# Cross-attention with a low-rank mixture: one load moved behind sixteen gathers on SyncE's queue, and four small steps moved later on GpSimd, ScalarE and VectorE

**Profile.** One profiled execution on the slowest core, in us unless ns is written; L12 is line 12 of the kernel. 1 busy time (PEld: TensorE's weight loads), 2 busy tenths in 40 slices (PEclk: granted clock), 3 DMA queues, 4 the chain that ended last, 5 costly groups with the idle time before them and its releaser, 6 DMA issues.

```text
span 1720.3 us, 22223 instructions
## 1 busy us (share of the span) xinstructions
PE 1567.6 (91%) x6496; PEld 1158.5 (67%) x6496; DVE 993.3 (58%) x1290; ACT 764.7 (44%) x1222; POOL 715.5 (42%) x523
## 2 busy tenths in 40 slices
PE   5988888898888888888975999999999999999999
PEld 3656565565655666665653777787878778787877
DVE  7788788888788877878872643332323233332312
ACT  5666667676666766666653411212121221212120
POOL 3778778787777878787852000000000000000000
PEclk9999999999999999999997999999999999999999
DMA  5889898988889888888877312040212112030202
GB/s 175 253 258 284 244 284 248 281 268 265 271 255 282 251 282 243 283 254 272 258 241 225 111 58 90 9 138 0 98 49 80 66 41 105 0 112 34 98 1 74
DMA packets 128155, 294.22 MB, mean 171 GB/s; under 512 B 34432, under 2 KB 39552, under 8 KB 128128
## 3 DMA queue, kind: packets, MB, share of 16 engines
q1 hardware_dynamic: 128128, 293.87, 54.7%
HBM read 125.87 MB, written 33.69 MB: 93 GB/s over the span
## 4 chain that ended last, share of the span: by engine, by line
PE 47%; SPq 39%; issue 6%; DMA 5%; DVE 1%; POOL 1%; ACT 1%; ACTq 0%; POOLq 0%
SPq L223 32%; PE scores L928 20%; PE scores L971 10%; PE attended L989 10%; PE spare L1008 2%; DMA gains<-gain 2%; DMA x_res<-in_x 1%; SPq L234 1%; DMA pt<-pb 1%; SPq L239 1%; SPq L229 1%; PE scores L943 1%; PE scores L946 1%; SPq L201 1%; SPq L215 1%
## 5 line engine op out<-in xcount | busy, mean ns | idle before, releaser
L342 POOL TENSOR_TENSOR pt_lo<-pt,pt_hi 128x512 fp32r<-128x512 f32 (+1 forms) x256 | 399.4, 1561 | 173.9 <-ACT pt_hi L411 173.3
L418 ACT ACTIVATE probs<-scores,neg_max 128x1024 f32<-128x1024 f32 x256 | 284.5, 1111 | 205.7 <-DVE neg_max L571 205.5
L571 DVE TENSOR_REDUCE neg_max<-scores 128x1 f32<-128x1024 f32 x256 | 311.8, 1218 | 104.2 <-PE scores L517 103.5
L580 DVE STREAM_TRANSPOSE pb<-probs 128x1024 f32<-128x1024 f32 x256 | 316.3, 1236 | 43.7 <-DMA pt<-pb 43.6
L853 POOL TENSOR_TENSOR rstd<-var_eps,minus_half 128x1 f32<-128x1 f32 x28 | 17.2, 614 | 609.3 <-DVE var_eps L1054 609.3
L517 PE MATMUL scores<-k_hi,q_hi 128*128 128x512 f32 x512 | 236.6, 543 | 23.2 <-ACT probs L418 14.0
L539 PE MATMUL attended<-pt_hi,v_hi 128*128 128x512 f32 x320 | 140.5, 439 | 123.5 <-POOL pt_lo L342 123.4
L411 ACT ACTIVATE pt_hi<-pt 128x512 fp32r<-128x512 f32 (+1 forms) x256 | 186.6, 729 | 93.9 <-DMA pt<-pb 86.1
L928 PE MATMUL scores<-nt_hi,w_hi 128*128 128x512 f32 x512 | 200.8, 392 | 2.5 <-DVE w_lo L1079 2.5
L872 ACT ACTIVATE hidden<-scores,b_col 128x512 f32<-128x512 f32 x64 | 44.2, 690 | 351.0 <-PE scores L928 351.0
L928 PE MATMUL scores<-nt_lo,w_hi 128*128 128x512 f32 x512 | 200.2, 391 | 0.0
(11 more groups left out here) (95 smaller groups left out, 2640.5 us busy)
## 6 DMA issues: line engine op xcount, KB each, us to landing
pt<-pb SPq DMA_DIRECT2D x1024, 128.0 KB, 2.7
x_raw<-in_x SPq DMA_DIRECT2D x32, 512.0 KB, 7.2
k_raw<-in_ctx SPq DMA_DIRECT2D x32, 512.0 KB, 4.8
gain_row<-gains SPq DMA_DIRECT2D x64, 256.0 KB, 4.4
x_res<-in_x SPq DMA_DIRECT2D x32, 512.0 KB, 6.9
x<-x_out SPq DMA_DIRECT2D x64, 256.0 KB, 4.5
first_n<-x SPq DMA_DIRECT2D x32, 512.0 KB, 3.5
result<-x SPq DMA_DIRECT2D x64, 256.0 KB, 3.7
```

The lines of the kernel that those rows point to most:

```text
L342: nc.gpsimd.tensor_tensor(pt_lo[2 * parity + half][:, :, keys, :], pt[2 * parity + half][:, :, keys, :], as_f32(hi[half][q][:]), ALU.subtr ...
L418: nc.scalar.activation(probs[j % 2][:], scores[j % 2][:], ACT.Exp, bias=neg_max[:, j:j + 1], accum_out=row_sum[b][:, j:j + 1]).then_inc(s_ ...
L571: nc.vector.tensor_reduce(neg_max[:, j:j + 1], scores[j % 2][:], AX_X, ALU.max, negate=True).then_inc(s_max, 1)
L580: nc.vector.transpose(pb[half][:, :, j % HALF, :], probs[j % 2][:]).then_inc(s_blocks, 1)
```

**Old kernel.**

- median of three runs: 1729.07 us (1722.16 to 1736.42)
- the profiled execution: 1722.16 us, of which the span is 1720.3 us
- TensorE busy: 1567.6 us (91%)
- VectorE busy: 993.3 us (58%)
- ScalarE busy: 764.7 us (44%)
- GpSimd busy: 715.5 us (42%)
- 16 DMA engines, hardware queue: 54.7% of the span, 293.87 MB

**Task.**

```python
x = x + xattn(layernorm(x), ctx, ctx, gamma)      # 8 heads per batch, q from x, k and v from ctx
    # qk = einsum('bhdq,bhdl->bhql', q, k) / sqrt(128);  sm = softmax(qk)
    # ret = einsum('bhql,bhdl->bhdq', sm, v)
x = x + ffn(layernorm(x), U, V, W1, b1, W2, b2)   # 8 experts of rank 64, mixed by a softmax
```

**Modification.** No operation is added or taken away. SyncE's slot issues `gather(h, half 0)` and `spread_gain(h - 1, 1)` ahead of `load_x(h + 2)` in place of behind it. GpSimd makes `scale_of_queries` at step 4 in place of 2, and `low_queries` at 6 in place of 5. ScalarE makes `queries` and `high_queries` at step 5 in place of 3. VectorE waits for its own statistics at step 3 in place of 2, and makes `variance` behind `blocks` of step 3 in place of step 2. `statistics` stays at steps 0 and 1.

```diff
             if not first:
                 load_residual(h - 1)
+            gather(h, n, 0, parity)
+            if not first:
+                spread_gain(h - 1, 1)
             if more:
                 sp.wait_ge(s_q32, h + 2)
                 load_x(h + 2)
-            gather(h, n, 0, parity)
-            if not first:
-                spread_gain(h - 1, 1)
...
-                if j == 2 and not last:
+                if j == 4 and not last:
                     scale_of_queries(h + 1, 1 - parity)
-                if j == 5 and not last:
+                if j == 6 and not last:
                     low_queries(h + 1, 1 - parity)
...
-                if j == 3 and not last:
+                if j == 5 and not last:
                     queries(h + 1, 1 - parity)
                     high_queries(h + 1, n + JB, 1 - parity)
...
-                if j == 2 and not last:
+                if j == 3 and not last:
                     dve.wait_ge(s_stat, h * 2 + 4)
...
-                if j == 2 and not last:
-                    variance(h + 1, 1 - parity)
                 if j == 2 and not early:
                     scale_attended(h - 2, n - 2 * JB, 1)
-                if j == 3 and not first:
-                    inverse_sums(h - 1, 1, 1 - parity)
+                if j == 3:
+                    if not last:
+                        variance(h + 1, 1 - parity)
+                    if not first:
+                        inverse_sums(h - 1, 1, 1 - parity)
```

**Effect.** New time over old: 1.0481, so slower.

The kernel after takes 1812.14 us (median of four runs, 1810.83 to 1814.56), against 1729.13 us before (median of four). The ratio is 1.0481 (95% interval 1.0436 to 1.0526), so it is 83 us slower. Forecast were 1792 us, within 1755 to 1832.

What follows compares the result with a forecast made beforehand. SyncE's full queue was taken to bound the kernel at 27.56 us a slot. The late load of x closes a loop whose terms sum to 29.9 us, 70 us more over 30 slots: 1722.2 + 70 = 1792 us, range 1755 to 1832.

Steps and rivals of the forecast that it cites:

- The bound: SyncE's queue: full with 43 DMAs a slot, it sets the attention's pace at 27.56 us a slot.
- The load of x is late in every slot: VectorE at `statistics`: stands still for x some 4.8 us in each of 30 slots, 145 us in all.
- Rival A: At `statistics`: the load is there in time and SyncE's queue stays full, 1722 to 1707 us; chance 5%.
- The size: Slots of heads 2 to 31: 29.9 us against 27.56, 2.3 us more in each of 30, so 70 us.
- number 5, the landing: Load of x, from issue to arrival, last term of the loop: 4.6 us taken, bounds 3.2 and 7.2.
- the lower bound's row: Landing of x: the load alone took 3.2 us, which would make the slot 28.5 us.
- The two waits taken out of VectorE's stretch: VectorE, landing to maxima of block n + 4: waits of 1.69 us (`pb`) and 1.01 us (scores) go, leaving 11.04.
- The gain: ScalarE to SyncE: the gain's send precedes the gather, which starts at 14.2 us, its block ready at 12.3.
- rival B: SyncE's gather: the loop closes without the gain, the gather starting with its block; slot 28.0 us, 1736 us; chance 6%.
- The later steps at cost 0: `scale_of_queries`, `queries`, `low_queries` and `variance` moved later: cost 0, with 4.8 us free for delay before the next head's scores.
- Rival C, the clock: TensorE in the new wait: its clock falls, 0.9 us more a slot, 30.8 us, 1819 us; chance 14%.

**Why the prediction came out as it did.**

**The bound.** Right for the kernels compared here. The attention went at the pace of SyncE's full queue, and two kernels that closed the loop at less than that came back to 27.5 and 27.6 us and no lower. But with two issues less the slot only went to 27.3, so something else stands close behind the queue; what it is isn't shown.

**The load of x is late in every slot.** Right, in place and sign. The wait at L585 is there in every slot, the one for `pb` is gone, and the gap behind slot 30 has its old length. Rival A is out: VectorE got to `statistics` 6 us ahead of the load.

**The size.** Forecast 70 us, measured 83 (87 between the profiled executions, to which the terms here add up). The loop's terms, from 559.10 to 589.79 us:

| term | forecast | measured |
|---|---|---|
| landing to end of maxima of n + 4 | 11.04 | 10.67 |
| to the end of the gain | 0.04 + 1.37 | 1.42 |
| to its send | 0.17 | 0.17 |
| to the start of the gather | 1.54 | 1.61 |
| to the issue of x | 11.13 | 10.81 |
| issue to read | 4.6 | 6.01 |
| sum | 29.9 | 30.69 |

The step that failed is number 5, the landing: I took 4.6 us, and the median was 5.6. That is 1.0 us a slot too little, 30 us. Ahead of the load was the broadcast, which I named and gave no price of its own, though its row has 3.6 us of landing from an issue only 0.57 us before. With the broadcast behind it the load takes 4.4 us, the number of slot 0. A store as large ahead of `k_raw` goes with 4.8 us; why the broadcast weighs more isn't shown. The other terms came to 30.45 - 5.6 = 24.85 us over all slots against 25.3, 0.45 us less, which took 13 of them back. The lone figure of 3.2 us, the lower bound's row, would have given 1750 us; in company no kernel came near it as a median. The estimate from DMA: Bandwidth & Descriptors (the Trainium skill, Anatomy of one DMA) is the same 3.2 us. That fits the lone load, and not the medians of 4.4 to 7.2 us measured here with other transfers in flight.

**The two waits taken out of VectorE's stretch.** Both went in this slot, where `variance` now stands at step 3 and the wait for scores is 0. The term was 0.37 us shorter still; no run shows why.

**The gain.** Right, and it made the difference between rival B (1736 us) and the forecast: taken out of the loop it gives 49 us, where 50 had been forecast. Of the queue's waits I had only one. The low values at L207 hold it 1.7 us a slot on the way to the gain. They are released before the gain is, so they shift the wait (3.6 us a slot in two places, 2.7 forecast in one) and don't lengthen it.

**The later steps at cost 0.** Nothing in the runs speaks against it in this order of the queue, where the four moves together even give 55 us. Alone, with the load ahead of the gather, they cost as much as the whole change; there the gather stands behind a load that waits for queries. "Cost 0" was true only beside the other half of the change.

**Rival C, the clock.** It came, and was too dear. I gave 14% to a fall in the new wait; of fifteen windows of 56 us between 60 and 900 us fourteen show a granted mean of 0.91 to 0.97, where before fourteen showed 1.00 (one of them in rows 2). I priced it at 27 us over all slots; taking away most of the falls gave 8. Which term of the loop holds them wasn't traced.

**What to carry to other kernels.**

A DMA moved back in a full, in-order queue is safe only as far as its reader has slack: add what is issued ahead of it and its landing, and set that against the reader's time from the same starting point; here 12.8 us stood against 11.1 and 5.6. Where it doesn't fit, the wait closes a loop through the queue, and everything that stands ahead of the next issue in any engine's order is part of the slot's length, down to a gain of 128 x 4 numbers. Move the reader together with the load, and try each half of a two-part reordering alone, since either can hide or make the cost of the other.

**What was not expected of the hardware.**

- A broadcast of 256 KB ahead on the same queue lengthened the landing of a 512 KB load by 1.2 us (5.6 against 4.4), while sixteen gathers of 128 KB follow in both. Elsewhere in the slot other traffic did nearly as much (5.3 us behind the eighth gather).
- The granted clock fell behind waits of TensorE of 3.48 and 3.60 us, where 6.76 us had been the case seen before; the windows behind them show 0.51 and 0.59. Taking the falls away, wholly in the one kernel and for the most part in the other, gave 41 and 8 us: in the first VectorE waited for the slowed score block, in the second it didn't. TensorE: Matmul & The Clock Gate (the Trainium skill, Why this matters for your kernels) warns of idle gaps between bursts of matmuls; these runs agree with that, and add that what a fall costs has to be read from who waits for TensorE behind it.
